# Folding the scan's states with eight 64x32 matmuls, and matmuls on constants between the folds

## The chip, the cores and the metric

One core of one Trainium2 chip runs the whole kernel. The metric is the device time in microseconds of one execution, lower is better.

## The reference

The input x is (64, 96, 28, 28) in float32. Each of the 64 images goes through four layers: a conditional convolution block with squeeze and excitation; a selective state space block (the part that takes most of the time, below); a token mixer over Fourier frequencies and a quantized feed-forward part; linear attention and a second quantized feed-forward part. The state space block, cut to what matters:

```python
xz = jnp.einsum('bchw,ce->bhwe', x, W_in) + b_in
xx, z = jnp.split(xz, 2, axis=-1)
xc = silu(depthwise_conv3x3(xx) + b_dw)            # 192 channels, L = 784 places
flat, flipped = xc.reshape(b, d, L), xc[:, :, ::-1, ::-1].reshape(b, d, L)
xl = jnp.swapaxes(jnp.concatenate([flat, flat, flipped, flipped], axis=1), 1, 2)
x_dbl = xl @ W_x                                    # dt_r (6), Bm (16), Cm (16)
delta = jax.nn.softplus(dt_r @ W_delta + b_delta)
# scan over L, for each of 16 states: h = exp(delta * A) * h + delta * u * B; y = sum of C * h, + D * u
# y1 and y2 as they are, y3 and y4 flipped back
out = layernorm(y1 + y2 + y3 + y4) * silu(z) @ W_out
```

So for each of 768 channels (192 in four copies) and 16 states there is a recurrence over 784 places, and the states are summed with the weights C, over the copies too.

## The kernel before

Images are taken one after the other; a software pipeline overlaps the scan of image i with the tail of image i-1 (layers 2 to 4) and the lead of image i+1 (layer 1 and the inputs of the scan). The loop over images is a hardware loop; its body, and one image before and one after it, are written out by generators.

The scan of one image is a sequence of NP = 48 **pairs**. A pair is one third s of the channels (64 of 192, in two copies on 128 partitions), one direction r (forward or reversed) and two neighbouring states n = 2m and 2m+1. Per pair:

- ScalarE makes `decay_even` (in PSUM) and `decay` (in SBUF): exp(delta x A), 128x784 each (`decaying`).
- VectorE makes `drive` for the even state (`driving`), GpSimd for the odd one and, at 31 of the pairs of an image, the first 320 columns for the even one (`front`). `Bb` is a row of B spread over 128 partitions by DMA.
- VectorE runs two scans of 128x784 (`scanning`, line 1391) into `state`, three buffers in turn.
- TensorE **folds** (`scan`, line 706 on): the two copies on 128 partitions are summed to 64 rows per state by a matmul with `fold`, two 64-row identities one above the other. Four matmuls of 128x64 on 392 columns: for half h of the places into bank h of S (`state_sum`), for state e into partitions 64e to 64e+63.
- VectorE multiplies S by `Cb` into `prod` (`product`, line 1244 through the helper tt); `Cb` holds the row C[2m] on partitions 0 to 63 and C[2m+1] on 64 to 127, 784 columns.
- TensorE **sums** (`summation`): two matmuls of 128x64 on `fold` add the two states of `prod` into Y (`scan_sum`), half h of the places on partitions 64h on, accumulated over the 16 pairs of a third. Reversed pairs are read backwards.

All fp32 matmuls show as two records each in the profile.

Each engine's queue is in a fixed order. In VectorE's queue a pair p stands as: drive (2p), scan (2p), product of pair p-1, other work, scan (2p+1), other work. In TensorE's: summation of p-1, other work, fold of p, other work. The other work (`between`) comes from generators that yield a place, and `go_on` runs those whose place has come; places are numbers in units of half a pair, from the tables AT, READ_AT, HEAD and slot. A fold waits for the pair's second scan and for `prod` of the pair before (which read S); `product` waits for the fold; `summation` waits for `product`.

```python
for p in range(NP):
    if p >= 1:
        summation(i, p - 1)
...
    go_on(between, 2 * p + 1)
...
    last.then_inc(folded.sem, 1)
    go_on(between, 2 * p + 2)
```

Other work on TensorE that the texts name: `bank<-rep,taps` is the 5x5 convolution of the lead (120 rows, 32 columns, four column groups side by side; 24 or 16 records at a place), `bank<-xin,expT` its expansion, `bank<-dwo 120*120` the mixing of expert kernels, `pair<-work,...` the tail (mixing, norms, feed-forward), `bank<-rep,wt` the 3x3 convolution (`conv3`, one per third), `pair<-work,wv` a small product of the attention. ScalarE applies silu to the result of conv3, 64 partitions and 392 columns at a time, into `xc` (the function pre, line 1010 on), and starts two DMAs from its own queue that copy each half of the channels' rows to the other 64 partitions. `alone()` increments a semaphore that nobody waits for; placed between a wait and an instruction it makes the wait stand by itself.

Of the kernel before, what the change touches and what calls it, by code (L numbers as in the profile page):

```python
# [106 lines left out]
LOG_AT.update({m: (AT["delta", m, 0] + 3.4, AT["delta", m, 0] + 5.4, AT["delta", m, 0] + 6.9) for m in range(NEAR, NK)})  # L107
KERNEL_AT = ((3, 5), (7, 9), (17, 19), (25, 27), (33, 35), (41, 43))
# [57 lines left out]
def build(nc, NB, A):  # L166
    ctx = ExitStack()
    with ctx:
# [19 lines left out]
        fold = sb("fold", [128, 64])  # L188
        mask = sb("mask", [C, C])
# [86 lines left out]
        Cb = sb("Cb", [128, SLOTS, L])  # L276
# [42 lines left out]
        xc_in, bc_st = sig("conv_out_copied", 32 * S3), sig("bc_stored", 32)  # L319
        dl_e, dl_l, dl_r, du_r = sig("delta_exp", NK), sig("delta_log", NK), sig("delta_ready", NK), sig("du_ready", NK)  # L320
        b_ld = [sig(f"b_loaded{s}", 16 * 2 * TURNS // BSLOTS) for s in range(BSLOTS)]
        c_ld = [sig(f"c_loaded{s}", 32 * TURNS // SLOTS) for s in range(SLOTS)]
        even_r, odd_r = sig("even_decay", NP), sig("odd_decay", NP)
        front_r = sig("drive_front", len(FRONTED))
# [32 lines left out]
        for dst, name in ((ident, "ident"), (fold, "fold"), (mask, "mask"), (group, "group"), (cosm, "cosm"), (sinm, "sinm"),  # L357
                          (expT, "expT"), (seT1, "seT1"), (seT2, "seT2"), (rT1, "rT1"), (rT2, "rT2"), (cmask, "cmask"),
                          (rb1, "rb1"), (seb1, "seb1"), (seb2, "seb2"), (bn1, "bn1"), (bn2, "bn2"), (bn3, "bn3"), (win, "win"), (winz, "winz"),
                          (b_in, "b_in"), (b_z, "b_z"), (wt3, "wt3"), (b3, "b3"), (alog, "alog"), (wx, "wx"), (bdl, "bdl"),  # L360
                          (dpr, "dpr"), (ln_g, "ln_g"), (ln_b, "ln_b"), (wout, "wout"), (w2T, "w2T"), (bn5, "bn5"),
                          (wqT, "wqT"), (wk, "wk"), (wv, "wv"), (wff, "wff")):
            param(dst.ap() if hasattr(dst, "ap") and callable(dst.ap) else dst, A[name])
# [51 lines left out]
        def _(sp):  # L415
            def alone():

                sp.sem_inc(sp_go.sem, 1)
# [38 lines left out]
            def pair_rows(i, q):  # L457

                return [row(i, NS + 2 * (q % (NS // 2)) + e, 64) for e in range(2)]

            def load_c(q, pair):
                for e, src in enumerate(pair):
                    sp.dma_start(Cb[64 * e:64 * e + 64, q % SLOTS, :], src).then_inc(c_ld[q % SLOTS].sem, 16)
# [8 lines left out]
            def b_rows(i, ahead):  # L472
                for b in range(BSLOTS, 2 * TURNS + (BSLOTS if ahead else 0)):
                    q, e = divmod(b - BSLOTS, 2)
                    yield 4 * q + 1.9 + 0.8 * e
                    src = row(i if b < 2 * TURNS else i + 1, b % NS, 128)
# [4 lines left out]
                    if e == 0 and 2 * q + 1 in FRONTED:  # L481
                        alone()
                        sp.wait_ge(front_r.sem, front_r.at(i, FRONTED.index(2 * q + 1) + 1))
                    load_b(b, src)

            def c_rows(i, ahead):
                for q in range(1, TURNS + (1 if ahead else 0)):
                    yield 4 * q - 3.4 if q > 1 else 0.9
                    pair = pair_rows(i if q < TURNS else i + 1, q)
                    if q > 1:  # L490
                        sp.wait_ge(prod_r.sem, prod_r.at(i, 2 * q - 2))
                    elif later(i):
                        sp.wait_ge(prod_r.sem, prod_r.at(i, 0))
                    load_c(q, pair)
# [80 lines left out]
        def _(pe):  # L575
# [83 lines left out]
            def pre(i, span):  # L659
# [11 lines left out]
                for s in range(S3):  # L671
                    yield AT["conv3", s]
                    pe.wait_ge(bank_read.sem, bank(span, "conv3", s) - 1)
                    loaded, count = rows3_in(s)
                    pe.wait_ge(loaded.sem, loaded.at(i, count))
                    for dx in range(3):
                        for a in range(4):
                            src = rep[0:96, s % 2, a, :].rearrange("p (y x) -> p y x", x=PW)[:, :, dx + 1:dx + 1 + HW]
                            last = mm(P[32 * a:32 * a + 32, 0:HALF], wt3[:, 2 * s + a % 2, dx, :], src, start=dx == 0, stop=dx == 2)
                    last.then_inc(bank_filled.sem, 1)  # L680
# [18 lines left out]
            def scan(i, *between):  # L699
# [15 lines left out]
                go_on(between, END)  # L715

            def summation(i, p):
# [195 lines left out]
        def _(act):  # L913
# [84 lines left out]
            def pre(i, span):  # L998
# [11 lines left out]
                for s in range(S3):  # L1010
# [224 lines left out]
        def _(v):  # L1235
# [127 lines left out]
            def scan(i, *between):  # L1363
                def product(i, p):
# [5 lines left out]
                    tt(two(prod[:, p % PRODS, :]), banks(S), two(Cb[:, q % SLOTS, :]), ALU.mult).then_inc(prod_r.sem, 1)  # L1370
# [240 lines left out]
def lay_out(p, NB):  # L1611
# [31 lines left out]
    a["b3"] = f["L1_conv_b_dw"][third]  # L1643
    rows = np.array([[(2 * (m % 2) + p // 64) * D2 + 64 * (m // 2) + p % 64 for m in range(NK)] for p in range(128)])
# [22 lines left out]
    a["fold"] = np.concatenate([np.eye(64)] * 2)  # L1667
# [26 lines left out]
```

## Time and profile before

| | us |
|---|---|
| median of 3 executions | 22394.94 |
| lowest, highest | 22356.52, 22437.51 |
| profiled execution, its own time | 22364.54 |
| profiled execution, span from first to last instruction | 22362.4 |
| mean granted TensorE clock in it (1 is 2.4 GHz) | 0.897 |

The profile is of one execution. Its page gives busy times by engine, the largest groups of instructions with the idle time ahead of them and who ended it, and the DMA issues; other views are cut to a stretch of time. The granted clock is a mean over two levels, 1.2 and 2.4 GHz: a clock of 0.90 is a fifth of the time at the lower one.

### The profile page before, as it was taken

The numbers are of one execution on the slowest core, as the hardware profiler recorded it, in microseconds if no ns is written. First come the engines' busy times: TensorE is split into PE (matmuls) and PEld (weight loads), VectorE is DVE, ScalarE is ACT, GpSimd is POOL, SyncE is SP. The second block draws the span as 40 slices with busy tenths as digits, with TensorE's granted clock in tenths as the row PEclk, the third lists the DMA queues.
The fourth block names the chain that finished last, engine by engine and source line by source line (L and its number), as shares of the span: only waits on it lengthen the run. The fifth ranks groups of instructions, "written<-read, shape, count | busy, mean of one in ns | idle before, by whom it ended". The sixth has DMA issues, their size and how long they took to land.

```text
span 22362.4 us, 342165 instructions
## 1 busy us (share of the span) xinstructions
PE 18712.8 (84%) x100834; PEld 6877.1 (31%) x100834; DVE 18678.0 (84%) x17938; ACT 15625.7 (70%) x21098; POOL 8082.4 (36%) x5893
## 2 busy tenths in 40 slices
PE   5888888888888888888888888888888888888887
PEld 1333333333333333333333333333333333333332
DVE  4888888888888888888888888888888888888887
ACT  3777767777677677777776777777767777777675
POOL 1333333333333333333333333333333333333332
PEclk8889899898898998988988989899999898998898
DMA  6555555555555555555554555555555555555552
GB/s 149 144 134 143 139 137 142 136 144 136 133 143 136 140 142 135 145 138 133 144 143 133 142 137 142 139 137 138 143 133 143 139 141 140 137 142 138 135 142 78
DMA packets 1418346, 3082.83 MB, mean 138 GB/s; under 512 B 207811, under 2 KB 786695, under 8 KB 1407858
## 3 DMA queue, kind: packets, MB, share of 16 engines
q1 hardware_dynamic: 1372146, 2992.85, 51.9%
q10 hardware_dynamic: 44032, 64.26, 1.1%
q8 instruction: 972, 15.93, 0.3%
q14 instruction: 1196, 9.80, 0.2%
HBM read 2796.25 MB, written 221.51 MB: 135 GB/s over the span
## 4 chain that ended last, share of the span: by engine, by line
PE 45%; issue 17%; DVE 17%; ACT 14%; DMA 2%; POOL 2%; ACTq 1%; DVEq 1%; SPq 0%; POOLq 0%
PE bank L582 17%; PE state_sum L582 12%; PE pair L582 11%; DVE state L1391 8%; PE scan_sum L582 4%; ACT work L927 4%; DVE drive L1244 3%; DVE work L1244 2%; ACT L927 2%; DVE delta L1244 2%; DMA rep<-expanded_images 1%; ACT decay L927 1%; ACT du L927 1%; POOL drive L1586 1%; ACT decay_even L927 1%
## 5 line engine op out<-in xcount | busy, mean ns | idle before, releaser
L1586 POOL TENSOR_TENSOR drive<-du,Bb 128x784 f32<-128x784 f32 x3072 | 5692.5, 1853 | 13699.7 <-DVE drive L1244 13697.0
L582 PE MATMUL state_sum<-state,fold 128*64 128x392 f32 x24576 | 5500.4, 575 | 1067.1 <-DVE state L1391 1064.1
L1391 DVE TENSOR_TENSOR_SCAN state<-decay_even,drive 128x784 f32<-128x784 f32 x3072 | 5500.2, 1790 | 118.6 <-ACT decay_even L927 4.5
L1391 DVE TENSOR_TENSOR_SCAN state<-decay,drive 128x784 f32<-128x784 f32 x3072 | 5546.0, 1805 | 12.2 <-issue 12.0
L927 ACT ACTIVATE decay_even<-delta,alog 128x784 f32<-128x784 f32 x3072 | 2821.4, 918 | 3006.5 <-DVE state L1391 2991.0
L1244 DVE TENSOR_TENSOR prod<-state_sum,Cb 128x784 f32<-128x784 f32 x3072 | 2952.2, 961 | 2187.1 <-PE state_sum L582 2184.8
L582 PE MATMUL scan_sum<-prod,fold 128*64 128x392 f32 x12288 | 2990.7, 568 | 1452.4 <-DVE prod L1244 1448.8
L582 PE MATMUL bank<-rep,taps 120*32 120x392 f32 x30720 | 2979.8, 515 | 105.8 <-DMA rep<-expanded_images 45.6
L582 PEld LDWEIGHTS state_sum<-state,fold 128*64 128x64 f32 x24576 | 1686.7, 152 | 4413.9 <-issue 2238.9
L927 ACT ACTIVATE decay<-delta,alog 128x784 f32<-128x784 f32 x3072 | 2889.3, 941 | 114.3 <-issue 71.4
L921 ACT ACT_TABLE_LOAD x1707 | 2190.1, 1283 | 394.6 <-issue 369.0
L1244 DVE TENSOR_TENSOR drive<-du,Bb 128x464 f32<-128x464 f32 (+1 forms) x3072 | 2277.2, 741 | 103.5 <-issue 91.5
L927 ACT ACT_TABLE_LOAD x1648 | 2114.4, 1283 | 31.4 <-DVE mean L1260 1.8
L1594 POOL TENSOR_TENSOR drive<-du,Bb 128x320 f32<-128x320 f32 x1984 | 1724.2, 869 | 73.8 <-DVE state L1391 3.6
L582 PEld LDWEIGHTS scan_sum<-prod,fold 128*64 128x64 f32 x12288 | 665.5, 144 | 3101.5 <-DVE prod L1244 2289.0
L927 ACT ACTIVATE dwo<-bank,bn 128x392 f32<-128x392 f32 x768 | 521.1, 679 | 1473.6 <-PE bank L582 1473.5
L582 PEld LDWEIGHTS bank<-rep,taps 120*32 120x32 f32 x30720 | 859.4, 111 | 2176.1 <-issue 2004.9
L927 ACT ACTIVATE work<-pair 96x392 f32<-96x392 f32 (+5 forms) x2560 | 1137.1, 483 | 485.5 <-PE pair L582 449.8
L582 PE MATMUL bank<-dwo,wdl 6*128 6x392 f32 x1536 | 779.1, 589 | 396.2 <-ACT du L927 270.2
L582 PE MATMUL bank<-rep,wt 96*32 96x392 f32 x4608 | 498.5, 570 | 235.4 <-ACT xc L927 228.4
L927 ACT ACTIVATE work<-work 96x392 f32<-96x392 f32 (+6 forms) x897 | 492.2, 594 | 243.3 <-DVE work L1244 240.0
L582 PE MATMUL pair<-work,mean 96*96 96x392 f32 (+1 forms) x1536 | 635.1, 536 | 30.1 <-ACT work L927 22.5
(170 smaller groups left out, 18134.1 us busy)
## 6 DMA issues: line engine op xcount, KB each, us to landing
Bb<-bc_rows SPq DMA_DIRECT2D x3072, 392.0 KB, 4.4
rep<-expanded_images SPq DMA_DIRECT2D x3840, 168.0 KB
Cb<-bc_rows SPq DMA_DIRECT2D x3072, 196.0 KB, 3.6
expanded_images<-image SPq DMA_DIRECT2D x1152, 112.0 KB, 2.5
rep<-conv_in_images SPq DMA_DIRECT2D x1152, 112.0 KB, 4.0
dwo<-in_pww SPq DMA_DIRECT2D x65, 1152.0 KB, 6.6
conv_in_images<-image SPq DMA_DIRECT2D x384, 112.0 KB, 2.6
xc<-xc ACTq DMA_DIRECT2D x384, 98.0 KB, 2.3
```

Of the source, the lines that this page charges most:

```text
L582: return pe.matmul(out, lhsT, rhs, start=start, stop=stop)
L921: act.preload_act_table_set(LOG_EXP)
L927: return act.activation(out, in_, f, bias=bias, scale=scale, **more)
L1244: return v.tensor_tensor(out, a, b, op)
L1391: v.tensor_tensor_scan(state[:, j % STATES, :], DP[:, 0:L] if j % 2 == 0 else decay[:, j // 2 % DECAYS, :], drive[:, j % 2, :], 0.0, ALU.m ...
L1586: pool.tensor_tensor(drive[:, j % 2, :], du[:, 2 * s + r, :], Bb[:, b % BSLOTS, :], ALU.mult).then_inc(drive_r.sem, 1)
L1594: pool.tensor_tensor(drive[:, 0, 0:FRONT], du[:, 2 * s + r, 0:FRONT], Bb[:, b % BSLOTS, 0:FRONT], ALU.mult).then_inc(front_r.sem, 1)
```

## The change

Four things change.

1. The fold is made of eight matmuls with a weight of 64x32 (`eye32`, 32-row identities one above the other): for row half g (partitions 64g on), place half h and state e, into bank g of S, partitions 32(2h+e) on. Channels are laid out so that the two copies of 32 channels are neighbouring blocks of 32 partitions; weights, biases, `fold` and the order of conv3's outputs follow that. The summation is four matmuls of 64x32, and Y keeps its layout.
2. `Cb` holds 392 columns, as place halves stand on partitions; `product` reads it twice through a repeated dimension.
3. ScalarE's `xc` step is four activations of 32 partitions and four DMA starts instead of two and two.
4. After each fold and the other work behind it, `warm` issues WARM[p] matmuls of 128x120 on `ident` and `wx` into columns 392 to 511 of Y, which nobody reads: 174 per image, at 39 of 48 pairs.

Signals between waits (`alone`) are added ahead of the fold and the summation and in SP's queue, where the wait for `front` moves ahead of the one for `drive`.

```diff
+WARM = (0, 0, 4, 10, 6, 4, 4, 4, 4, 0, 4, 4, 4, 4, 4, 4, 0, 4, 4, 4, 0, 4, 4, 0, 0, 4, 4, 4, 4, 10, 4, 4, 0, 4, 4, 4, 4, 2, 4, 0, 4, 6, 6, 4, 4, 4, 4, 6)
...
+        eye32 = sb("eye32", [128, 32])
...
-        Cb = sb("Cb", [128, SLOTS, L])
+        Cb = sb("Cb", [128, SLOTS, HALF])
...
-                return [row(i, NS + 2 * (q % (NS // 2)) + e, 64) for e in range(2)]
+                n = 1 + NS + 2 * (q % (NS // 2))
+                halves = [slice(h * HALF, (h + 1) * HALF) for h in range(2)]
+                rows = [bc_dram[i, n:n + 2, cols] if isinstance(i, int) else
+                        bc_dram[bass.ds(i, 1), n:n + 2, cols].rearrange("b e l -> (b e) l") for cols in halves]
+                return [t.unsqueeze(1).to_broadcast([2, 32, HALF]) for t in rows]
...
+            n = 2 * (a % 2) + a // 2
-            last = mm(P[32 * a:32 * a + 32, 0:HALF], wt3[:, 2 * s + a % 2, dx, :], src, start=dx == 0, stop=dx == 2)
+            last = mm(P[32 * n:32 * n + 32, 0:HALF], wt3[:, 2 * s + a % 2, dx, :], src, start=dx == 0, stop=dx == 2)
...
                     pe.wait_ge(state_r.sem, state_r.at(i, 2 * p + 2))
                     if p >= 1 or later(i):
                         pe.wait_ge(prod_r.sem, prod_r.at(i, p))
-                    for h in range(2):
-                        for e in range(2):
-                            j = 2 * p + e
-                            last = mm(S[64 * e:64 * e + 64, 512 * h:512 * h + HALF], fold[:, :], half(state[:, j % STATES, :], h))
+                    alone()
+                    for e in range(2):
+                        j = 2 * p + e
+                        for h in range(2):
+                            n = 2 * h + e
+                            for g in range(2):
+                                rows = slice(64 * g, 64 * g + 64)
+                                last = mm(S[32 * n:32 * n + 32, 512 * g:512 * g + HALF], eye32[rows, :], half(state[rows, j % STATES, :], h))
                     last.then_inc(folded.sem, 1)
                     go_on(between, 2 * p + 2)
+                    warm(WARM[p])
                 go_on(between, END)
+
+            def warm(n):
+
+                for _ in range(n):
+                    mm(Y[:, HALF:512], ident[:, :], wx[:, 0:4, :].rearrange("p m n -> p (m n)")[:, 0:512 - HALF], False, False)
...
                 pe.wait_ge(prod_r.sem, prod_r.at(i, p + 1))
-                term = prod[:, p % PRODS, :] if r == 0 else prod[:, p % PRODS, ::-1]
-                for h in range(2):
-                    last = mm(Y[64 * h:64 * h + 64, 0:HALF], fold[:, :], half(term, h), False, p % GROUP == GROUP - 1)
+                alone()
+                for g in range(2):
+                    for h in range(2):
+                        rows = slice(64 * h, 64 * h + 64)
+                        term = half(prod[rows, p % PRODS, :], g)
+                        n = 2 * (h if r == 0 else 1 - h) + g
+                        last = mm(Y[32 * n:32 * n + 32, 0:HALF], eye32[rows, :], term if r == 0 else term[:, ::-1], False, p % GROUP == GROUP - 1)
...
-                    for h in range(2):
-                        rows, cols = slice(64 * h, 64 * h + 64), slice(HALF * h, HALF * h + HALF)
+                    quarters = [(slice(32 * n, 32 * n + 32), slice(32 * (n ^ 1), 32 * (n ^ 1) + 32), slice(HALF * (n % 2), HALF * (n % 2) + HALF))
+                                for n in range(4)]
+                    for rows, _, cols in quarters:
                         last = ac(xc[s][rows, cols], P[rows, 0:HALF], ACT.Silu, bias=b3[rows, s:s + 1])
...
-                    for h in range(2):
-                        rows, other, cols = slice(64 * h, 64 * h + 64), slice(64 - 64 * h, 128 - 64 * h), slice(HALF * h, HALF * h + HALF)
+                    for rows, other, cols in quarters:
                         act.dma_start(xc[s][other, cols], xc[s][rows, cols]).then_inc(xc_in.sem, 16)
...
-                    tt(two(prod[:, p % PRODS, :]), banks(S), two(Cb[:, q % SLOTS, :]), ALU.mult).then_inc(prod_r.sem, 1)
+                    tt(two(prod[:, p % PRODS, :]), banks(S), Cb[:, q % SLOTS, :].unsqueeze(1).to_broadcast([128, 2, HALF]), ALU.mult).then_inc(prod_r.sem, 1)
```

TensorE's queue around one fold of the loop, before (`prod` and `state` are the scan's, the name after the comma is the weight or the other operand):

```order
L582 MATMUL state_sum<-state,fold 64x392 [waits prod_ready,state_ready]
L582 MATMUL state_sum<-state,fold 64x392 x3
L598 REGISTER_ALU
L582 MATMUL bank<-xin,expT 64x392 [waits bank_read]
L582 MATMUL bank<-xin,expT 64x392
L582 MATMUL pair<-work,sinm 99x192 x4
L726 REGISTER_ALU
L582 MATMUL scan_sum<-prod,fold 64x392 [waits prod_ready]
L582 MATMUL scan_sum<-prod,fold 64x392
L582 MATMUL pair<-work,sinm 99x192 x4
L706 REGISTER_ALU
```

and with the change:

```order
L592 MATMUL state_sum<-state,eye 32x392 [waits state_ready,prod_ready]
L592 MATMUL state_sum<-state,eye 32x392 x7
L608 REGISTER_ALU
L592 MATMUL bank<-xin,expT 64x392 [waits bank_read]
L592 MATMUL bank<-xin,expT 64x392
L592 MATMUL pair<-work,sinm 99x192 x4
L592 MATMUL scan_sum<-wx,ident 128x120 x4
L747 REGISTER_ALU
L592 MATMUL scan_sum<-prod,eye 32x392 [waits prod_ready]
L592 MATMUL scan_sum<-prod,eye 32x392 x3
L592 MATMUL pair<-work,sinm 99x192 x4
L717 REGISTER_ALU
```

The fold and the summation have twice the matmuls at half the size, and four matmuls on constants stand between the mixing and the summation.

ScalarE's queue at one third of conv3, before:

```order
L927 ACTIVATE xc<-bank,b 64x392 [waits summed]
L927 ACTIVATE xc<-bank,b 64x392
L1022 DMA xc<-xc 64x392 [waits bank_read]
L1022 DMA xc<-xc 64x392
L921 ACT_TABLE_LOAD
L1075 REGISTER_ALU
```

and with the change:

```order
L952 ACTIVATE xc<-bank,b 32x392 [waits summed]
L952 ACTIVATE xc<-bank,b 32x392 x3
L1047 DMA xc<-xc 32x392 [waits bank_read]
L1047 DMA xc<-xc 32x392 x3
L946 ACT_TABLE_LOAD
L1100 REGISTER_ALU
```

Two activations and two DMA starts more stand ahead of the next table load and the decay for the scan.

## Rows read from the trace of the kernel before

**Rows 1.** The page, busy time (us, share of the span, instructions) of each engine.

```profile
PE 18712.8 (84%) x100834; PEld 6877.1 (31%) x100834; DVE 18678.0 (84%) x17938; ACT 15625.7 (70%) x21098; POOL 8082.4 (36%) x5893
```

**Rows 2.** The page, costliest groups: busy us, mean ns | idle before, releaser.

```profile
L582 PE MATMUL state_sum<-state,fold 128*64 128x392 f32 x24576 | 5500.4, 575 | 1067.1 <-DVE state L1391 1064.1
...
L1244 DVE TENSOR_TENSOR prod<-state_sum,Cb 128x784 f32<-128x784 f32 x3072 | 2952.2, 961 | 2187.1 <-PE state_sum L582 2184.8
L582 PE MATMUL scan_sum<-prod,fold 128*64 128x392 f32 x12288 | 2990.7, 568 | 1452.4 <-DVE prod L1244 1448.8
```

**Rows 3.** Windows of three stretches: length, each engine's busy us (instructions), granted clock, DMA.

```profile
10599.10:10669.40 70.30, 60.71 (x322) 21.31 (x324) 61.16 (x53) 57.50 (x78) 25.19 (x19) 0.90 0.67 157
10669.40:10807.00 137.60, 123.45 (x792) 47.69 (x789) 122.17 (x113) 102.41 (x123) 52.59 (x39) 0.96 0.61 147
10807.00:10934.60 127.60, 100.19 (x466) 35.65 (x464) 107.11 (x114) 84.96 (x132) 48.57 (x34) 0.89 0.46 129
```

**Rows 4.** VectorE's waits in them, in order: us in total, times, longest.

```profile
DVE prod L1244 <- PE state_sum L582: 8.5, 5, 4.8
...
DVE prod L1244 <- PE state_sum L582: 12.0, 9, 2.9
...
DVE prod L1244 <- PE state_sum L582: 8.7, 5, 2.5
DVE work L1244 <- PE pair L582: 6.0, 2, 4.6
```

**Rows 5.** Timeline, a full place: start us, us, engine, instruction, [idle <-releaser].

```profile
10692.98 1.54 PE L582 MATMUL state_sum<-state,fold 128*64 128x392 f32 x8
...
10694.34 0.83 PE L582 MATMUL bank<-xin,expT 96*64 96x392 f32 x4
...
10695.80 1.88 DVE L1391 TENSOR_TENSOR_SCAN state<-decay,drive 128x784 f32<-128x784 f32 x1
...
10696.58 0.88 PE L582 MATMUL scan_sum<-prod,fold 128*64 128x392 f32 x4
...
10698.86 1.54 PE L582 MATMUL state_sum<-state,fold 128*64 128x392 f32 x8
...
10700.33 2.21 PE L582 MATMUL bank<-rep,taps 120*32 120x392 f32 x24
10700.50 0.97 DVE L1244 TENSOR_TENSOR prod<-state_sum,Cb 128x784 f32<-128x784 f32 x1 [0.47 <-PE state_sum L582]
```

**Rows 6.** Timeline, a cold place.

```profile
10646.57 2.88 PE L582 MATMUL state_sum<-state,fold 128*64 128x392 f32 x8
...
10649.55 0.97 DVE L1244 TENSOR_TENSOR prod<-state_sum,Cb 128x784 f32<-128x784 f32 x1 [4.76 <-PE state_sum L582]
```

**Rows 7.** Timeline, the third convolution.

```profile
10868.68 1.18 ACT L927 ACTIVATE xc<-bank,b 64x392 f32<-64x392 f32 x2
10869.89 1.12 ACTq L1022 DMA_DIRECT2D xc<-xc  x2
...
10869.99 2.90 PE L582 MATMUL bank<-rep,wt 96*32 96x392 f32 x24 [3.20 <-ACT xc L927]
...
10873.49 0.25 DVE L1244 TENSOR_TENSOR work<-pair,mask 96x96 f32<-96x96 f32 x1 [4.64 <-PE pair L582]
```

**Rows 8.** Timeline, matmuls on 64 rows: two row groups, two banks.

```profile
10630.08 2.22 PE L582 MATMUL pair<-work,wout 64*96 64x392 f32 x12
```

**Rows 9.** Windows of state_sum on TensorE, the stretches of rows 3: length, busy us.

```profile
10599.10:10669.40 70.30, 17.50 (x78) 0.90 0.67 157
10669.40:10807.00 137.60, 31.30 (x158) 0.96 0.61 147
10807.00:10934.60 127.60, 34.79 (x152) 0.89 0.46 129
```

**Rows 10.** Groups by shape on TensorE, the 31st image: busy us, mean ns.

```profile
L582 PE MATMUL bank<-dwo 120*120 120x120 f32 x8 | 1.1, 280 | 0.0
```

**Rows 11.** Groups by shape on ScalarE, the whole span.

```profile
L927 ACT ACTIVATE delta<-bank,bdl 128x392 f32<-128x392 f32 x768 | 447.0, 582 | 121.5 <-PE bank L582 121.5
```

More of the change, by code:

```diff
@@ L318, in build @@
         g_in, g_rs, g_pw, g_sh, xn1_r = sig("group_stats"), sig("group_rstd"), sig("group_power"), sig("group_shift"), sig("xn1_ready")
-        xc_in, bc_st = sig("conv_out_copied", 32 * S3), sig("bc_stored", 32)
+        xc_in, bc_st = sig("conv_out_copied", 64 * S3), sig("bc_stored", 32)
         dl_e, dl_l, dl_r, du_r = sig("delta_exp", NK), sig("delta_log", NK), sig("delta_ready", NK), sig("du_ready", NK)
@@ L322, in build @@
         c_ld = [sig(f"c_loaded{s}", 32 * TURNS // SLOTS) for s in range(SLOTS)]
+        front_r = sig("drive_front", len(FRONTED))
         even_r, odd_r = sig("even_decay", NP), sig("odd_decay", NP)
-        front_r = sig("drive_front", len(FRONTED))
         drive_r, state_r, folded, prod_r, summed = (sig("drive_ready", NU), sig("state_ready", NU), sig("states_folded", NP),
@@ L355, in bc @@
             return ap.partition_broadcast(p)
-        for dst, name in ((ident, "ident"), (fold, "fold"), (mask, "mask"), (group, "group"), (cosm, "cosm"), (sinm, "sinm"),
+        for dst, name in ((ident, "ident"), (fold, "fold"), (eye32, "eye32"), (mask, "mask"), (group, "group"), (cosm, "cosm"), (sinm, "sinm"),
                           (expT, "expT"), (seT1, "seT1"), (seT2, "seT2"), (rT1, "rT1"), (rT2, "rT2"), (cmask, "cmask"),
@@ L457, in pair_rows @@
             def pair_rows(i, q):
-                return [row(i, NS + 2 * (q % (NS // 2)) + e, 64) for e in range(2)]
+                n = 1 + NS + 2 * (q % (NS // 2))
[3 more added lines that the diff above has]
+                return [t.unsqueeze(1).to_broadcast([2, 32, HALF]) for t in rows]
             def load_c(q, pair):
-                for e, src in enumerate(pair):
-                    sp.dma_start(Cb[64 * e:64 * e + 64, q % SLOTS, :], src).then_inc(c_ld[q % SLOTS].sem, 16)
+                for h, src in enumerate(pair):
+                    sp.dma_start(Cb[64 * h:64 * h + 64, q % SLOTS, :], src).then_inc(c_ld[q % SLOTS].sem, 16)
             def inputs(i, ahead):
@@ L475, in b_rows @@
                     yield 4 * q + 1.9 + 0.8 * e
+                    if e == 0 and 2 * q + 1 in FRONTED:
+                        alone()
+                        sp.wait_ge(front_r.sem, front_r.at(i, FRONTED.index(2 * q + 1) + 1))
+                        alone()
                     src = row(i if b < 2 * TURNS else i + 1, b % NS, 128)
@@ L480, in b_rows @@
                     sp.wait_ge(drive_r.sem, drive_r.at(i, 4 * q + 2 + e + 1))
-                    if e == 0 and 2 * q + 1 in FRONTED:
-                        alone()
-                        sp.wait_ge(front_r.sem, front_r.at(i, FRONTED.index(2 * q + 1) + 1))
+                    alone()
                     load_b(b, src)
@@ L493, in c_rows @@
                         sp.wait_ge(prod_r.sem, prod_r.at(i, 0))
+                    if q > 1 or later(i):
+                        alone()
                     load_c(q, pair)
@@ L708, in scan @@
                         pe.wait_ge(prod_r.sem, prod_r.at(i, p))
-                    for h in range(2):
-                        for e in range(2):
-                            j = 2 * p + e
-                            last = mm(S[64 * e:64 * e + 64, 512 * h:512 * h + HALF], fold[:, :], half(state[:, j % STATES, :], h))
+                    alone()
+                    for e in range(2):
[5 more added lines that the diff above has]
+                                last = mm(S[32 * n:32 * n + 32, 512 * g:512 * g + HALF], eye32[rows, :], half(state[rows, j % STATES, :], h))
                     last.then_inc(folded.sem, 1)
                     go_on(between, 2 * p + 2)
+                    warm(WARM[p])
                 go_on(between, END)
+            def warm(n):
+                for _ in range(n):
+                    mm(Y[:, HALF:512], ident[:, :], wx[:, 0:4, :].rearrange("p m n -> p (m n)")[:, 0:512 - HALF], False, False)
             def summation(i, p):
@@ L726, in summation @@
                 pe.wait_ge(prod_r.sem, prod_r.at(i, p + 1))
-                term = prod[:, p % PRODS, :] if r == 0 else prod[:, p % PRODS, ::-1]
-                for h in range(2):
-                    last = mm(Y[64 * h:64 * h + 64, 0:HALF], fold[:, :], half(term, h), False, p % GROUP == GROUP - 1)
+                alone()
+                for g in range(2):
[4 more added lines that the diff above has]
+                        last = mm(Y[32 * n:32 * n + 32, 0:HALF], eye32[rows, :], term if r == 0 else term[:, ::-1], False, p % GROUP == GROUP - 1)
                 last.then_inc(summed.sem, 1)
@@ L1642, in lay_out @@
     a["wt3"] = np.where(one, w3.transpose(2, 1, 0, 3)[:, :, :, :, None], 0).reshape(96, S3 * 2, 3, 32)
-    a["b3"] = f["L1_conv_b_dw"][third]
-    rows = np.array([[(2 * (m % 2) + p // 64) * D2 + 64 * (m // 2) + p % 64 for m in range(NK)] for p in range(128)])
+    a["b3"] = f["L1_conv_b_dw"][np.array([[64 * s + 32 * (p // 64) + p % 32 for s in range(S3)] for p in range(128)])]
+    rows = np.array([[(2 * (m % 2) + p // 32 % 2) * D2 + 64 * (m // 2) + 32 * (p // 64) + p % 32 for m in range(NK)] for p in range(128)])
     a["alog"], a["wx"] = f["L1_conv_A_log"][rows], f["L1_conv_W_x"][rows]
@@ L1666, in lay_out @@
     a["ident"] = np.eye(128)
-    a["fold"] = np.concatenate([np.eye(64)] * 2)
+    a["fold"] = np.repeat(np.eye(64).reshape(2, 32, 64), 2, axis=0).reshape(128, 64)
+    a["eye32"] = np.concatenate([np.eye(32)] * 4)
     heads = np.arange(C) // 16
```

## The prediction, made before the change was run

> **What bounds the kernel now.** First the page's busy times [rows 1]: TensorE and VectorE are each busy for 84% of 22362.4 us. The loop over pairs runs 3072 times, so a pair takes 22362.4 / 3072 = 7.28 us, of which VectorE works 18678.0 / 3072 = 6.08. Next the costliest groups [rows 2]: VectorE's wait ahead of `prod` is 2187.1 us, 2184.8 of it for the fold into state_sum, 34.1 us per image. TensorE waits 1448.8 us for `prod` ahead of the summation and 1064.1 for the scan ahead of the fold. So VectorE sets the pace, and where it stands still a fold has mostly not ended; the two engines take turns in waiting.
>
> Then one image, the 31st, in three stretches: pairs 0 to 9, 10 to 29 and 30 to 47 [rows 3]. Length less busy time leaves TensorE idle for 9.6, 14.2 and 27.4 us, 51.2 in all; the clock is 0.90, 0.96 and 0.89. VectorE waits 8.5, 12.0 and 8.7 us for folds, in 19 places, and 6.0 us for small matmuls in `pair` [rows 4]. That is 29.2 us for folds, where the average image has 34.1.
>
> Last the timeline at three places. A full one [rows 5]: TensorE goes without a gap from fold (1.54 us) through expand, mixing and summation (0.88) to the next fold. That fold starts at 10698.86, though its scan ended at 10697.68, and `prod` waits 0.47. A cold one [rows 6]: the fold takes 2.88 us instead of 1.54, and `prod` waits 4.76. And the third convolution [rows 7]: VectorE waits 4.64 us for a matmul of `wv`, which stands in TensorE's queue behind `bank<-rep,wt`, and that waited 3.20 us for ScalarE's `xc` activations.
>
> **The fold.** Four matmuls of 128x64 become eight of 64x32. Before, they run in twos, so a fold is two passes of 392 columns; the summation, two matmuls side by side, is one [rows 5]. A pass is thus 1.54 - 0.88 = 0.66 us at the full clock. The eight new ones have eight tiles, two row groups by four column groups. Four column tiles together show in `bank<-rep,taps`: 24 records, twelve matmuls, in 2.21 us, three passes [rows 5]. Two row tiles together show in `pair<-work,wout`: 12 records, six matmuls, in 2.22 us, again three [rows 8]. No row has both at once. The new fold lies between 0.88 and 1.54 us; I take about 0.9, since each half is seen. In the three stretches TensorE is busy with folds for 17.5, 31.3 and 34.8 us [rows 9]; with 0.88 for every eight records they would take 8.6, 17.4 and 16.7. It gains 8.9, 13.9 and 18.1 us, 40.9 per image, if all are warm.
>
> **The summation** goes from two matmuls of 128x64 to four of 64x32 on four different column groups: again one pass, 0.88 us, no cost. It has a danger of its own: two row groups now write the one bank scan_sum, each into its own partitions. In [rows 8] the two row groups write two banks, and no row shows one bank under two. The Trainium skill, page TensorEngine Tiling (Array Packing), section Restrictions and Gotchas, says that different row tiles can't access the same PSUM bank at the same time; by that rule the summation would be two passes, 1.54 us. I keep one pass, as the four write different partitions, and rival 3 has the other.
>
> **The matmuls on constants.** The table asks for 36, 70 and 68 of them in the three stretches, 174 per image, at 39 of 48 pairs, 120 columns each. By columns one is 0.66 x 120 / 392 = 0.20 us; four of 120x120 (8 records) take 1.1 us with their tail, so 0.28 at most [rows 10]. I take 0.20, and at each place one more change of tile shape: a fold hands over to `rep,taps` after 1.47 us (10698.86 to 10700.33), to `expT` after 1.36 (10692.98 to 10694.34) [rows 5], so 0.11. That makes 8.0, 15.8 and 15.4 us, 39.2 per image. The Trainium skill, same page, section Tiling Modes, has a change of tiling mode drain the engine; the trace agrees, with these 0.11 us. They stand between a fold and the next summation, where TensorE often waits for `prod`: 1448.8 / 64 = 22.6 of its 51.2 idle us stand right there, a share of 0.44. But not every matmul stands at such a place, so I let 0.4 of each stretch's idle time absorb them: 3.8, 5.7 and 11.0 us. The rest lies on TensorE's path.
>
> **Sum per stretch** (fold, constants, absorbed): -8.9 + 8.0 - 3.8 = -4.7; -13.9 + 15.8 - 5.7 = -3.8; -18.1 + 15.4 - 11.0 = -13.7. VectorE gains only where it waits, so the third is cut to 7 of its 8.7: 4.7 + 3.8 + 7 = 15.5 us. The average image waits 34.1 / 29.2 as long; I take 17.
>
> **The clock.** The constants fill pauses, the shorter folds make new ones. I expect the granted clock to rise from about 0.90 to 0.94. What other matmuls gain is 1.5 us per image: at [rows 7] `wt` would be 0.7 shorter (2.90 against the 2.21 that as many records take in [rows 5]), and I count two such places.
>
> **ScalarE.** `xc` is made by four activations of 32 partitions, not two of 64, and by four DMA starts. Two activations took 1.18 us, 0.59 each [rows 7]; one of 128 partitions takes 0.58 [rows 11]. Partitions don't count, so each third of the channels costs 1.18 us more. The two DMA starts took 1.12 us [rows 7]; four of half the size cost between nothing and 1.12 more. The second third lies wholly on the path of [rows 7] and lengthens that wait; the others are partly covered by scans. I take 2 us per image; the ends are 0 and 3 x 2.3 = 6.9.
>
> **The rest.** `Cb` is half as long, so its loads move half the bytes. No transfer stands among VectorE's waits [rows 4], so this gains nothing. `prod` has as many elements as before and keeps its 961 ns [rows 2]. TensorE gets two more signals per pair between its waits. A release takes 0.1 us now (fold's end 10700.40, `prod` 10700.50 [rows 5]), so two more cost 0 to 0.2 us per pair, mostly under running matmuls: 0.5 us per image.
>
> **Forecast.** -17 - 1.5 + 2 + 0.5 = -16 us per image, x 64 = -1024. From the profiled execution's 22364.5 us that gives 21340; the median shown, 22394.9, is 30 above it, so 21370.
>
> **Rivals.**
> 1. *VectorE alone is left as the bound.* The constants fall into pauses throughout and every cold fold turns warm, so all waits for folds go: 34.1 x 64 = 2182, less 2 x 64 for ScalarE: 22395 - 2054 = 20340. For it: TensorE idles 51.2 us per image and its folds shrink by 40.9. Against: [rows 5] has no room for 0.9 us. Chance 0.14.
> 2. *The eight tiles don't all run together (slower).* They run as two waves of four, the fold stays at 1.54, and TensorE only carries the constants: 39.2 - 20.5 = 18.7 us. With 0.6 of it at places with a full queue that is 11.3, with 2.5 for ScalarE and signals 13.8, x 64 = 880: 23280. It decides from a fold of about 1.3 us on. For it: no row has row and column tiles at once. Chance 0.07.
> 3. *The summation is two passes:* +0.66 x 48 = 31.7 us on TensorE. The folds' 40.9 us were worth 17, so this costs 31.7 x 17 / 40.9 = 13, and -3 x 64 = -190 stays: 22200. Chance 0.08.
> 4. *The constants and ScalarE take the gain.* At 0.28 a matmul they cost 14 us more, 0.6 of it on the path, and ScalarE is at its upper end, 5 more: -16 + 8.4 + 5 = -2.6, or with less absorbed up to +5: 22230 to 22720, say 22450. For it: in [rows 5] a place's 0.9 us is more than the fold's 0.66. Chance 0.11.
>
> The forecast's own case has 0.60, from 20900 to 21900.
>
> **Chances.** A measurement of this kernel tells 0.3%, 67 us, from no change. Faster: 0.60 + 0.14 and most of rival 3, 0.80. Same: parts of 3 and 4, 0.06. Slower: rival 2 and more than half of 4, 0.14. The range, 20500 to 22300, leaves out half of 1, all of 2 and half of 4.
>
> **What would show it.** Groups of state_sum at 0.9 us show the fold; groups of `scan_sum<-prod` still at 0.88 show that two row groups can share the bank. VectorE's wait ahead of `prod` should fall from 2187 to about 1000 us, the clock rise to some 0.94, TensorE's busy time stay near 18500, and VectorE's wait for `wv` grow to 5 or 6 us. Waits ahead of `prod` below 500 us mean rival 1; above 1800 with folds of 0.9, the constants are in the way and I am wrong about where idle time takes them up.

## The result and the profile after

The changed kernel takes 22967.8 us (median of 4 runs, 22894.8 to 22984.1); the kernel before, run beside it, takes 22375.7. The ratio is 1.0254 (1.0222 to 1.0287): slower by 2.5%, where 4.6% less was forecast, and outside the range. Over 64 images that is +9.3 us per image in place of -16. One of the four runs of experiment 5 below fell into a slower state (26773.0 us at a granted clock of 0.566), and that experiment's figures are of its other three runs.

First the page: the clock in 40 slices, and the groups that answer to [rows 2].

```profile
PE 19305.8 (84%) x159970; PEld 8638.1 (38%) x159970; DVE 18668.0 (82%) x17938; ACT 15823.8 (69%) x21482; POOL 8107.6 (35%) x5893
...
PEclk8989989998999999999999989989999899899998
...
L1269 DVE TENSOR_TENSOR prod<-state_sum,Cb 128x784 f32<-128x784 f32 x3072 | 2948.5, 960 | 2298.7 <-PE state_sum L592 2275.8
...
L592 PE MATMUL state_sum<-state,eye 64*32 64x392 f32 x49152 | 3098.5, 553 | 916.1 <-DVE state L1416 916.1
L592 PE MATMUL scan_sum<-prod,eye 64*32 64x392 f32 x24576 | 2844.0, 534 | 1011.2 <-DVE prod L1269 1011.1
```

The fold did what was expected: state_sum keeps TensorE busy for 3098.5 us and not 5500.4, 37.5 us less per image. Yet VectorE waits longer for it, 2275.8 us against 2184.8 [rows 2], and TensorE's busy time rose by 593 us. The constants have a row of their own on TensorE (first row) and on its weight loads (second).

```profile
L592 PE MATMUL scan_sum<-wx,ident 128*128 128x120 f32 x22272 | 3243.1, 295 | 0.0
```

```profile
L592 PEld LDWEIGHTS scan_sum<-wx,ident 128*128 128x128 f32 x22272 | 3037.5, 207 | 948.2 <-issue 837.2
```

Second, VectorE's other waits over the whole span.

```profile
DVE prod L1269 <- PE state_sum L592: 2275.8, 1105, 6.3
DVE work L1269 <- PE pair L592: 596.1, 180, 7.9
```

Its longest wait for a small matmul in `pair` is 7.9 us, where [rows 7] had 4.64. Third, the 31st image in the same three stretches of pairs as [rows 3].

```profile
10829.00:10898.60 69.60, 60.18 (x500) 25.98 (x500) 60.91 (x54) 56.71 (x75) 24.80 (x19) 0.95 0.57 136
10898.60:11042.80 144.20, 128.47 (x1156) 56.49 (x1153) 122.34 (x113) 103.53 (x125) 52.58 (x40) 0.94 0.51 132
11042.80:11180.40 137.60, 108.41 (x849) 50.89 (x847) 107.22 (x114) 87.47 (x138) 48.92 (x35) 0.88 0.36 106
```

They changed by -0.7, +6.6 and +10.0 us. VectorE has the same work in each; it only stands still longer. One image can be off the mean, so each pair's length, from scan to scan, was also averaged over images 2 to 63: -1.9, +3.4 and +6.7 us. All figures per stretch below are such averages.

The middle stretch shows at a full place, pairs 13 to 15 (timeline; start us, us).

```profile
10926.63 1.54 PE L592 MATMUL pair<-work,sinm 99*99 99x192 f32 x8
10926.81 1.78 DVE L1416 TENSOR_TENSOR_SCAN state<-decay,drive 128x784 f32<-128x784 f32 x1
...
10928.01 1.05 PE L592 MATMUL scan_sum<-wx,ident 128*128 128x120 f32 x8
...
10928.99 0.86 PE L592 MATMUL scan_sum<-prod,eye 64*32 64x392 f32 x8
10929.15 1.79 DVE L1416 TENSOR_TENSOR_SCAN state<-decay_even,drive 128x784 f32<-128x784 f32 x1
...
10929.78 1.54 PE L592 MATMUL pair<-work,sinm 99*99 99x192 f32 x8
...
10931.26 0.89 PE L592 MATMUL state_sum<-state,eye 64*32 64x392 f32 x16
...
10932.31 0.97 DVE L1269 TENSOR_TENSOR prod<-state_sum,Cb 128x784 f32<-128x784 f32 x1 [1.37 <-PE state_sum L592]
```

The fold is that of pair 14, and its scan ended at 10928.59 (10926.81 + 1.78). It starts 2.67 us later, at 10931.26, behind four constants, the summation of pair 13 and `sinm`. VectorE has made the next scan meanwhile, is free at 10930.94 and waits 1.37 us for the fold. From the first `sinm` to the summation it is 2.36 us. The third stretch shows at the 3x3 convolution of [rows 7].

```profile
11108.55 2.35 ACT L952 ACTIVATE xc<-bank,b 32x392 f32<-32x392 f32 x4
11110.94 2.44 ACTq L1047 DMA_DIRECT2D xc<-xc  x4
...
11111.03 4.15 PE L592 MATMUL bank<-rep,wt 96*32 96x392 f32 x24 [7.12 <-ACT xc L952]
...
11115.54 1.96 PE L592 MATMUL scan_sum<-wx,ident 128*128 128x120 f32 x8
...
11115.79 0.25 DVE L1269 TENSOR_TENSOR work<-pair,mask 96x96 f32<-96x96 f32 x1 [7.92 <-PE pair L592]
```

Four activations take 2.35 us where two took 1.18. TensorE waits 7.12 us for them, then runs `wt` at the lower clock (4.15 us against 2.90), and VectorE waits 7.92 us.

### The profile page after: what moved, and what is told of

The parts are those of the page before. It is cut to its first block, busy times and chain, and to the rows that moved or that the text cites. A ratio compares the mean times of both kernels' runs of the same rounds, so it can differ in the third digit from the quotient of the medians.

```text
span 22892.7 us, 469965 instructions
## 1 busy us (share of the span) xinstructions
PE 19305.8 (84%) x159970; PEld 8638.1 (38%) x159970; DVE 18668.0 (82%) x17938; ACT 15823.8 (69%) x21482; POOL 8107.6 (35%) x5893
## 4 chain that ended last, share of the span: by engine, by line
PE 41%; issue 18%; ACT 18%; DVE 14%; DMA 3%; ACTq 3%; POOL 2%; SPq 1%; DVEq 1%; POOLq 0%
PE bank L592 16%; PE pair L592 11%; PE scan_sum L592 9%; DVE state L1416 7%; PE state_sum L592 4%; ACT work L952 4%; ACT L952 3%; ACT decay L952 2%; ACTq L1047 2%; DVE work L1269 2%; DMA rep<-expanded_images 2%; DVE drive L1269 2%; ACT xc L952 2%; ACT decay_even L952 2%; ACT L946 1%
## 5 line engine op out<-in xcount | busy, mean ns | idle before, releaser
L1416 DVE TENSOR_TENSOR_SCAN state<-decay_even,drive 128x784 f32<-128x784 f32 x3072 | 5500.4, 1790 | 189.4 <-ACT decay_even L952 78.9
L1269 DVE TENSOR_TENSOR prod<-state_sum,Cb 128x784 f32<-128x784 f32 x3072 | 2948.5, 960 | 2298.7 <-PE state_sum L592 2275.8
L592 PE MATMUL state_sum<-state,eye 64*32 64x392 f32 x49152 | 3098.5, 553 | 916.1 <-DVE state L1416 916.1
L592 PE MATMUL scan_sum<-prod,eye 64*32 64x392 f32 x24576 | 2844.0, 534 | 1011.2 <-DVE prod L1269 1011.1
L592 PEld LDWEIGHTS scan_sum<-wx,ident 128*128 128x128 f32 x22272 | 3037.5, 207 | 948.2 <-issue 837.2
L592 PE MATMUL bank<-rep,taps 120*32 120x392 f32 x30720 | 3046.0, 525 | 361.8 <-ACT image L952 249.7
L592 PE MATMUL scan_sum<-wx,ident 128*128 128x120 f32 x22272 | 3243.1, 295 | 0.0
L592 PEld LDWEIGHTS state_sum<-state,eye 64*32 64x32 f32 x49152 | 639.5, 110 | 2722.1 <-issue 2706.3
L592 PEld LDWEIGHTS scan_sum<-prod,eye 64*32 64x32 f32 x24576 | 505.4, 107 | 1672.4 <-issue 1452.4
L592 PE MATMUL bank<-dwo,wdl 6*128 6x392 f32 x1536 | 724.7, 552 | 327.9 <-ACT du L952 167.9
L592 PE MATMUL bank<-rep,wt 96*32 96x392 f32 x4608 | 592.2, 661 | 453.2 <-ACT xc L952 448.6
```

The source lines that it names most:

```text
L592: return pe.matmul(out, lhsT, rhs, start=start, stop=stop)
L1269: return v.tensor_tensor(out, a, b, op)
L1416: v.tensor_tensor_scan(state[:, j % STATES, :], DP[:, 0:L] if j % 2 == 0 else decay[:, j // 2 % DECAYS, :], drive[:, j % 2, :], 0.0, ALU.m ...
```

## The experiments

Three theories of the loss: **A**, the constants delay folds and summations; **B**, they pay for themselves by the clock; **C**, ScalarE's longer xc step is the loss. A difference is always to the kernel before in the same series (medians 22387 for experiments 1 to 4, 22407 for 5 to 8, 22390 for 9 to 11, 22442 for 12), and divided by 64 for one image; the changed kernel stands at +592 us, +9.3 per image.

**Experiment 1: the changed kernel without constants.**

```
-WARM = (0, 0, 4, 10, 6, ...
+WARM = (0,) * NP
```

> The changed kernel with all 174 matmuls on constants per image left out (they feed nothing that is read). Theory A, the constants stand in TensorE's queue ahead of summations and folds that VectorE waits for: at 0.27 us each they are 47 us of TensorE's work per image; about a third of it, 14 us, lies on the path, so the time falls by 14 x 64 = 900 us, to about 22070, below the kernel before. Theory B, the constants pay for themselves by the granted clock: without them the clock falls from 0.907 to 0.87 or lower, folds of 0.89 us turn cold, and the time stays within 200 us of 22970. Theory C, ScalarE's longer xc step is the whole loss: the time stays near 22900 and VectorE's waits of pairs 38 and 39 don't change.

22350.3 us, ratio 0.998 (0.9969 to 0.9992): -0.6 per image, so the constants cost 9.8. The clock did fall as B has it, to 0.839, but the time fell too. A stands, at some 70% of its 900 us; B is not refuted by this, as it may take a part back.

**Experiment 2: xc by two activations.** Each fills one half of the columns on all 128 partitions; the four DMA starts then write the wrong quarters over.

```
-for rows, _, cols in quarters:
-    last = ac(xc[s][rows, cols], P[rows, 0:HALF], ACT.Silu, bias=b3[rows, s:s + 1])
+for cols in (slice(0, HALF), slice(HALF, L)):
+    last = ac(xc[s][:, cols], P[:, 0:HALF], ACT.Silu, bias=b3[:, s:s + 1])
```

> The changed kernel with xc made by two activations of all 128 partitions, one for each half of the columns, in place of four of 32 partitions; the four DMA starts stay, and write the quarters that the activations filled with the wrong half. ScalarE is 1.18 us shorter for each third. Theory A (constants): little, 0 to 150 us below 22970. Theory C (ScalarE's step of 4 + 4 costs 5 us per image at pairs 38 to 40): half of that comes back, 2 to 3.5 us per image, so 22740 to 22840. If ScalarE's step costs nothing, no difference (within 60 us).

22598.1 us, ratio 1.0094 (1.0073 to 1.0115), +3.3 per image: two activations fewer per third are worth 6.0, more than the 5 that C had for starts and activations together.

**Experiment 3: the kernel before with four activations and four starts.**

```
-for h in range(2):
-    rows, cols = slice(64 * h, 64 * h + 64), slice(HALF * h, HALF * h + HALF)
+quarters = [(slice(32 * n, 32 * n + 32), slice(32 * (n ^ 2), 32 * (n ^ 2) + 32), slice(HALF * (n // 2), HALF * (n // 2) + HALF))
+            for n in range(4)]
+for rows, _, cols in quarters:
     last = ac(xc[s][rows, cols], P[rows, 0:HALF], ACT.Silu, bias=b3[rows, s:s + 1])
...
-for h in range(2):
-    rows, other, cols = slice(64 * h, 64 * h + 64), slice(64 - 64 * h, 128 - 64 * h), slice(HALF * h, HALF * h + HALF)
+for rows, other, cols in quarters:
     act.dma_start(xc[s][other, cols], xc[s][rows, cols]).then_inc(xc_in.sem, 16)
```

> The kernel before with the xc step alone made as long as in the changed one: four activations of 32 partitions and four DMA starts per third, in the old layout. Theory C: + 5 us per image, 22375 + 320 = 22700. By the prediction's term: + 2 us, 22500. Theory A: nothing over 100 us.

22767.8 us, ratio 1.0167 (1.0146 to 1.0189), +5.9 per image; the prediction's 2 is refuted. 5.1 of it comes at pairs 38 and 39, and VectorE's longest wait for `pair` is the changed kernel's 7.9 us:

```profile
DVE work L1244 <- PE pair L582: 690.9, 189, 7.9
```

**Experiment 4: the kernel before with the constants alone** (the table, `warm` and its call behind each fold).

> The kernel before with the constants alone, by the same table (they write unread columns and nothing else changes). Theory A: 47 us more of TensorE's work per image on queues that are fuller by the longer folds, half of it on the path: + 20 to 25 us per image, 23650 to 23950. Theory B (they pay by the clock): within 200 us of 22375, with the clock at 0.93 or more. Theory C: + 5 us per image at most.

22932.1 us, ratio 1.024 (1.0219 to 1.0261), +8.5 per image: neither A's 20 to 25 nor B's nothing. The clock rose from 0.897 to 0.950. A and B both act, and A is the larger. By stretch it is -2.2, +8.7 and +3.2 us in the traces: the middle one, full of work, pays.

**Experiment 5: experiments 1 and 2 together**, so the new fold with its signals and starts.

> The changed kernel without the matmuls on constants and with two activations for xc: of the change there are left the fold and summation on row and column tiles, two signals per pair and two more DMA starts per third. If the costs simply add up (constants 9.6 us per image by experiment 1, activations 5.8 by experiment 2): 22350 - 370 = 21980, ratio 0.982. If the constants' absence makes the third convolution cold and ScalarE's chain is hidden behind that: 22200 or more.

21904.2 us, ratio 0.9777 (0.9752 to 0.9802), -7.9 per image. Experiments 1 and 2 add up to -6.5, so in the changed kernel constants and activations hide some 1.3 us of each other. The same place in this kernel:

```profile
10516.18 1.54 PE L592 MATMUL pair<-work,sinm 99*99 99x192 f32 x8
10516.36 1.78 DVE L1416 TENSOR_TENSOR_SCAN state<-decay,drive 128x784 f32<-128x784 f32 x1
...
10517.66 0.86 PE L592 MATMUL scan_sum<-prod,eye 64*32 64x392 f32 x8
...
10518.71 1.79 DVE L1416 TENSOR_TENSOR_SCAN state<-decay_even,drive 128x784 f32<-128x784 f32 x1
...
10519.92 0.89 PE L592 MATMUL state_sum<-state,eye 64*32 64x392 f32 x16
...
10520.98 0.97 DVE L1269 TENSOR_TENSOR prod<-state_sum,Cb 128x784 f32<-128x784 f32 x1 [0.48 <-PE state_sum L592]
```

From `sinm` to the summation it is 1.48 us. Four constants thus cost 2.36 - 1.48 = 0.88 us. The fold starts 1.78 us after its scan's end in place of 2.67, and `prod` waits 0.48 us in place of 1.37: here their time reaches VectorE whole. Behind the 5x5 convolution, `rep,taps`, the same four cost more: at the full clock, from its last record to the summation it is 1.50 us with them and 0.42 without (medians over the two traces), so 1.08 us. What is lost in turn is clock, which stands at 0.850.

**Experiment 6: experiment 5 with constants at 17 pairs**, picked by the pairs behind which experiment 1 was longer.

```
-WARM = (0,) * NP
+WARM = tuple(w if p <= 4 or 7 <= p <= 10 or 32 <= p <= 39 or p >= 43 else 0 for p, w in enumerate(TABLE))
```

(TABLE is the change's table; the kernel has the 48 numbers written out.)

> As experiment 5, but with the matmuls on constants of the table kept at pairs 0 to 4, 7 to 10, 32 to 39 and 43 to 47, where leaving them out made an image's pairs longer (7, 9, 36, 40 and 44: 6.6 us per image together), and none at pairs 5 and 6, 11 to 31 and 40 to 42, where they delayed folds. Theory A (a constant costs where the queue is full, and pays where the next fold would be cold): 4 us per image under experiment 5, about 21700, with the clock between 0.85 and 0.91. If the clock follows only the image's total, it equals experiment 5 or lies above it.

22031.1 us, ratio 0.9846 (0.9819 to 0.9873), -5.9 per image, 2.0 over experiment 5, with the clock at 0.884. The choice was bad: pair 6 alone, with constants at pair 4 ahead of it and none of its own, is 1.5 us longer than in experiment 5.

**Experiment 7: the kernel before with the two signals per pair.**

```
 pe.wait_ge(prod_r.sem, prod_r.at(i, p))
+alone()
...
 pe.wait_ge(prod_r.sem, prod_r.at(i, p + 1))
+alone()
```

> The kernel before with TensorE's two signals per pair alone, between its wait and the fold, and between its wait and the summation. A release grew from 0.05 to 0.15 us in the changed kernel: at the 48 folds 0.1 us each, if all lay on the path 4.8 us per image, + 307. By the prediction's 0.5 us: + 32, not to be told from no change. I expect + 50 to + 150, as most folds start behind other matmuls.

22605.3 us, ratio 1.0096 (1.0075 to 1.0117): +3.1 per image, above my 50 to 150 us. 0.1 us at each of 48 folds would be at most 4.8.

**Experiment 8: the kernel before with four starts, two activations** (the second half of experiment 3's edit).

> The kernel before with its two activations for xc, but with four DMA starts of 32 partitions in place of two of 64. Experiment 3 (activations and starts together) was + 380. If each part costs by its length (1.18 us of activations, 1.1 us of starts per third): + 180. If the starts are hidden, as the next small matmul waits only for the activations: 0 to + 60.

22552.4 us, ratio 1.0069 (1.0049 to 1.0089), +2.3 per image. Starts are not hidden. In the traces, four of them hold ScalarE's queue for 2.77, 2.45 and 2.44 us at the three thirds (means of images 2 to 63), where two hold it for 1.15, 1.12 and 1.12.

**Experiment 9: the changed kernel with short constants.**

```
-mm(Y[:, HALF:512], ident[:, :], wx[...][:, 0:512 - HALF], False, False)
+mm(Y[:, HALF:HALF + 24], ident[:, :], wx[...][:, 0:24], False, False)
```

> The changed kernel with constants of 24 columns in place of 120, as many of them. In the changed kernel's trace one costs 0.22 us (two records 0.11 apart). If that is columns: 0.05 us each, of the 39 us per image 8 are left, and with the handover of some 0.1 to 0.2 us per place 12 to 16: two thirds of the 620 us of experiment 1 come back, 22550, less what the clock takes. If it is the load of 128x128 weights and the change of tile shape: no difference, 22970.

23547.2 us, ratio 1.0521 (1.0503 to 1.0538), +18.1 per image: no theory had it slower than the changed kernel. The page's clock, and the rows of the constants:

```profile
PEclk8888888888888888888888888888888888888887
```

```profile
L592 PE MATMUL scan_sum<-wx,ident 128*128 128x24 f32 x22272 | 3214.4, 287 | 0.0
```

```profile
L592 PEld LDWEIGHTS scan_sum<-wx,ident 128*128 128x128 f32 x22272 | 3237.9, 219 | 1017.3 <-issue 921.1
```

A fifth of the columns leaves TensorE's time for them nearly as it was (3214.4 us against 3243.1), and that is not the lower clock alone: where both traces have the full clock, a constant follows the last after 0.21 us with 24 columns and 0.22 with 120. So columns don't set their price. The load of 128x128 weights, as long with either (219 and 207 ns a record), is the candidate that is left; no run varied the weights. The expectation's second half had the same time for the whole, too, and there it missed. What short constants don't do is hold the clock up: 0.848 against 0.907. That splits the bill: constants without effect on the clock cost 18.1 + 0.6 = 18.7 us per image against experiment 1 (clock 0.839), and the clock that the long ones hold gives 8.8 back. The split is approximate, as it takes both sorts to delay alike, and it holds for this kernel, whose queue the constants fill: 4.2 of the 8.8 us come back at pair 5 alone.

**Experiment 10: experiment 5 with xc's starts on SyncE.**

```
-act.dma_start(xc[s][other, cols], xc[s][rows, cols]).then_inc(xc_in.sem, 16)
+def twins(span):
+    for s in range(S3):
+        yield READ_AT["conv3", s] + 0.5
+        sp.wait_ge(bank_read.sem, bank(span, "conv3", s))
+        alone()
+        for n in range(4):
+            cols = slice(HALF * (n % 2), HALF * (n % 2) + HALF)
+            sp.dma_start(xc[s][32 * (n ^ 1):32 * (n ^ 1) + 32, cols], xc[s][32 * n:32 * n + 32, cols]).then_inc(xc_in.sem, 16)
```

> Experiment 5 (no constants, two activations) with the four DMA starts of each third of xc on SyncE's queue in place of ScalarE's. By experiment 8 two of them cost 146 us on ScalarE; four moved away give that or more back: 21630 to 21790. If SyncE comes to them late (it has the loads of C and B rows in its queue) the matmul behind them waits longer, and it comes out at 21930 or above.

21821.7 us, ratio 0.9743 (0.9727 to 0.9759), -8.9 per image. The gain is 1.0, less than expected.

**Experiment 11: experiment 10 with 20 constants** (the expectation says 28), 4, 4, 2, 4, 4 and 2 at pairs 7, 8, 34, 35, 38 and 43.

> Experiment 10 with 28 constants per image, at pairs 7, 8, 34, 35, 38 and 43 alone, where experiment 6 was shorter than experiment 5 in the pairs behind them. If the clock that they hold up is worth more than they cost there: 1 to 2 us per image, 60 to 130 under experiment 10. If not: within 60 us or above it.

21827.6 us, ratio 0.9746 (0.973 to 0.9762), clock 0.858: no difference.

**Experiment 12: experiment 10 with 76 constants in TensorE's own pauses.** The trace of experiment 5 has these ahead of a summation at nine pairs: 7, 19, 29, 31, 35 and 44 to 47 (1.3 to 4.5 us each, the mean of images 2 to 63). Those nine carry 44 of the change's 174 constants; 130 stand where there is next to none.

```
-WARM = (0,) * NP
+WARM = tuple({7: 6, 19: 12, 29: 4, 31: 6, 35: 4, 44: 8, 45: 16, 46: 8, 47: 12}.get(p, 0) for p in range(48))
```

> Experiment 10 with 76 constants per image, only behind the folds of pairs 7, 19, 29, 31, 35 and 44 to 47, where TensorE stands idle for 1.3 to 4.5 us ahead of the summation, and at each place fewer than that pause holds at 0.22 us each. If a constant costs where its queue has no pause (theory A), these cost nothing: 21820 or lower, down to 21700 if the warmer stretches behind them are on the path, with the clock up from 0.849 to 0.87 or more. If constants cost wherever they stand, by change of tile shape and weight loads: 76 of 174 of experiment 1's 620, 22090.

21752.5 us, ratio 0.9686 (0.9665 to 0.9706), -10.8 per image, clock 0.901: faster than experiment 10 by 1.9, whose interval it doesn't meet, and the fastest version here. Pair 45:

```profile
10647.21 3.73 PE L601 MATMUL scan_sum<-wx,ident 128*128 128x120 f32 x32
...
10651.75 0.95 DVE L1275 TENSOR_TENSOR prod<-state_sum,Cb 128x784 f32<-128x784 f32 x1
...
10652.85 1.26 PE L601 MATMUL scan_sum<-prod,eye 64*32 64x392 f32 x8 [1.91 <-DVE prod L1275]
```

Sixteen constants end 1.9 us before the summation can start: nobody waits for them.

## Why the prediction was wrong

Experiments 5, 2 and the changed kernel are one chain: constants come in, then two more activations. Experiments 8 and 7 price starts and signals, on the kernel before. Per image:

| term | predicted | measured |
|---|---|---|
| fold, clock left to itself | | -7.9 - 2.3 - 3.1 = -13.3 |
| constants, net of clock | | 3.3 + 7.9 = +11.2 |
| fold, constants and clock together | -17 - 1.5 = -18.5 | -2.1 |
| ScalarE: activations, starts | +2 | +6.0 + 2.3 = +8.3 |
| signals | +0.5 | +3.1 |
| sum | -16 | +9.3 |

The shares are not fixed prices. Two activations more per third cost 3.7 us on the kernel before (experiment 3 less 8), 6.0 in the changed kernel and 7.3 without constants (experiments 5 to 1). The fold's row also holds the shorter `Cb` and the new order of waits in SyncE's queue, which no run took out.

**Right:** the fold's length (0.89 us, rival 2 falls) and its 40.9 us on TensorE (37.5). `prod` keeps its 960 ns. The price of four constants came out near the 4 x 0.20 + 0.11 = 0.91 that was predicted, with 0.88 and, behind `rep,taps`, 1.08. That is in part luck: I worked it from columns, and experiment 9 shows that columns don't set it. Rival 3 falls: the summation, two row groups on one bank, takes 0.86 us and not 1.54. The rule of the Trainium skill, page TensorEngine Tiling (Array Packing), section Restrictions and Gotchas, that different row tiles can't access one PSUM bank at the same time, does not show in this kernel, where they write different partitions of it; the measurement decides.

**The step that failed most: "I let 0.4 of each stretch's idle time absorb them", and the sum per stretch built on it.** I took TensorE's time in a stretch as one sum, in which a fold's gain at one place pays for a constant at another. (The 0.44 behind the 0.4 set the mean image's 22.6 us against the 31st image's 51.2; against the mean image's 57.0 it is 0.40.) By experiment 5 there are pauses ahead of a summation worth the name at nine pairs, and three of every four constants stand at others. By stretch, the fold gave -3.2, -4.6 and -5.0 us (experiment 5 less 7 and 8) and the constants took +0.8, +7.5 and +1.9 (experiments 5 to 2), together -2.4, +2.9 and -3.1 where -4.7, -3.8 and -7 were forecast. The largest miss is the middle one, full of work. TensorE's idle time, span less busy time over 64, is 57.0 us per image before, 71.1 in experiment 5 and 52.9 in experiment 2. So they did fill 18 us of pauses, near my 20.5, and cost 11.2 all the same: what the total absorbs says nothing about the places that delay VectorE. Some constants may also have gone into the pauses ahead of folds (15.5 us per image in experiment 5, the longest at pairs 20 and 31); how many stays open.

**The third stretch** came out at +6.7. Beside the -3.1 of fold and constants it has +5.4 for the activations (changed kernel against experiment 2), +2.5 for the starts and +1.9 for the signals. VectorE stands there for the chain xc, `wt`, `wv`, of which the fold is no part. I had read it in [rows 7] and put 2 us on it.

**The clock** was forecast at 0.94 and came out at 0.907. I had it as a bonus of 1.5 us. It is a price of the fold: with the shorter folds and nothing in their place the clock falls from 0.897 to 0.850. What such a fall costs is less clear. In the changed kernel 0.907 in place of 0.848 is worth 8.8 us per image, which the constants buy at twice that (18.7, experiments 1 and 9). In experiment 12, where nobody waits for the constants, 0.901 in place of 0.849 comes with a gain of only 1.9. So a mean clock has no fixed price in this kernel.

**ScalarE** came out at its upper end (6.9) and over it. I had three thirds at 2.3 us each and held two of them for mostly covered. Four starts also hold the queue for 1.3 to 1.6 us more than two, where I had 1.12 at most. The steps of pairs 38 and 39 follow each other, so a late first one delays the second, and TensorE, having stood still for 7 us, runs `wt` at the lower clock.

**The signals** cost six times the 0.5 us. I took them for hidden under running matmuls. What share is the slower release and what the clock (0.890 against 0.897) stays open.

**Rival 4** was the nearest: constants and ScalarE take the gain. Its mechanism is the right one. Its 0.28 us per constant holds behind `rep,taps` (1.08 / 4 = 0.27) and not behind matmuls like `sinm` (0.22), and its upper 22720 fell short by 250 us, as its sum starts from the same -16. My own test, "above 1800 with folds of 0.9, the constants are in the way", is met at 2275.8. Open is how far the signals' cost in the new kernel is that of the old one, since they weren't taken out there.

## What to carry to other kernels

Add up gains and costs by place, not by stretch: filler work is free only where its own queue stands idle right behind it, so count how many of the fillers stand at such places (44 of 174 here), and put as many there as the pause holds. When a change shortens TensorE's work, ask what clock it loses, and at which places that delays anyone. A change of layout that doubles a step on another engine must be followed along the chain that it feeds; here two activations over all partitions, partly overwritten, do what four narrow ones did.

## What the hardware showed

- A fold of eight 64x32 matmuls on two row groups and four column groups runs as one pass: 0.89 us, with four of 128x64 at 1.54.
- Matmuls of 128x128 weights with 24 columns take nearly as long as with 120 (287 and 295 ns a record; 0.21 and 0.22 us from one to the next at the full clock), but the granted clock was 0.848 with the short and 0.907 with the long.
- Four activations of 32 partitions and 392 columns take 2.35 us, so one takes 2.35 / 4 = 0.59 us, no less than one of 64 or 128 [rows 7, 11].
- Two signals per pair on TensorE, 96 per image, cost 199 us in 22407, 0.9%.
